# Another order of loads and splits in the opening, the ffn weight rounded in PSUM banks, and FP4 clamps written back into PSUM

## The chip, the cores and the metric

The kernel runs on one core of one Trainium2 chip. The metric is the device time of one execution in microseconds, from before its first to after its last instruction. Engines: PE is TensorE's matmul (PEld its weight load), DVE is VectorE, ACT is ScalarE, POOL is GpSimd, SP is the engine whose queue issues nearly all DMA transfers.

## The reference, cut to what matters

One gated block of a Flamingo type on x of 32 x 128 tokens with 512 features: attention in which every token attends between its own 16 heads, and then a feed forward layer with FP4 rounded weights and activations.

```python
# _layernorm: (x - mean) / sqrt(var + eps), no affine
Q = (layernorm(x) @ Wq.T + bq).reshape(b, s, 16, 32)
K, V = (ctx @ Wk.T + bk), (ctx @ Wv.T + bv)           # both reshaped alike
weight = softmax(einsum('bshd,bsgd->bshg', Q, K))     # 16 x 16 for each token
attn = einsum('bshg,bsgd->bshd', weight, V)
x = x + tanh(g_xattn) * (attn @ Wo.T + bo)
# ffn: quantize_nvfp4 of the weight and of layernorm(x), blocks of 16:
#   bs_q = e4m3(amax of the block / (6 * tensor_scale));  xq = round_e2m1(x / (bs_q * tensor_scale))
#   the weight's tensor_scale is its largest absolute value / (448 * 6)
out = einsum('mbk,nbk->mn', xq * xs, wq * ws) * output_scale + bias
x = x + tanh(g_ffn) * out
```

## The kernel before

**Tiles.** 32 tiles of 128 tokens (t = 0 to 31), each 128 partitions x 512 features of f32. The engines run as five programs written by hand, one per engine, which meet in semaphores only. Each engine has an opening (a list of calls in a fixed order) and then `step(i)` for i = 0 to 34, in which the stages of several tiles are interleaved: step i holds scores, softmax and attention of tile i, the projections of K, Q and V of tile i + 1, the output projection of tile i - 1, quantisation of tile i - 2 and feed forward of tile i - 3. The order inside an engine is fixed by the order of the calls; there is no planner.

**Projections.** f32 matmuls are made of three passes in fp32r: each operand is split in a high part (ScalarE's copy to fp32r, `high_w`, `high_x`, `high_ctx`, `high_o`) and a low part (operand minus high part, `low_w` on VectorE, `low_x` and `low_ctx` on GpSimd, `low_o` on VectorE). A projection is twelve matmuls of 512 columns (lines 922 to 924). The four weights are loaded and split in halves of 128 x 1024. Wq and Wo share the buffer `wraw[0]`, Wk and the ffn weight `wraw[1]`, Wv `wraw[2]`, which holds intermediates of the ffn weight afterwards. Wq is centred first: PE takes the mean of its rows into bank b_oT (`mean_q`), VectorE subtracts it (`centre_w`, line 637).

**From K and Q to scores.** VectorE transposes K (`K_T`, line 651) and Q (`Q_T`, line 657) by heads, GpSimd adds the biases (`bias_K`, line 289; `bias_Q`, line 293), SP spreads K over a block diagonal tile KBD in four DMAs (`spread_K`). KBD and PBD are zeroed by GpSimd at the start. VectorE takes the maximum and the difference of the scores (`scores_max`), ScalarE the exponential, VectorE the sum (`exp_sum`), GpSimd normalises (`normalise_P`, line 302), VectorE transposes (`P_T`, line 678), SP spreads P into PBD (`spread_P`). PE attends (line 992), VectorE transposes the heads (`heads_T`), PE transposes to features (`transpose_o`).

**The ffn weight.** It is loaded into `wraw[1]` once Wk is split. VectorE takes the block maxima (`weight_max`), PE transposes the row maxima and broadcasts the one maximum (`weight_max_rows`, `weight_max_all`, both in step 0), VectorE makes the block scales in eleven small dependent instructions (`weight_scales`, lines 778 to 788). Then for each of four quarters a of 128 x 512: divide by the block scale (`weight_over_scale(a)`, GpSimd, line 342), the rounding step (`weight_steps(a)`, ScalarE, line 508), add and subtract it (`weight_add`, `weight_subtract`, VectorE, lines 792 and 797), two clamps (`weight_clamp`, ScalarE, lines 512 and 514), multiply by the block scale (`weight_dequantise`, VectorE, line 802), transpose on PE (`weight_f`). All of this lives in `wraw[1]` and `wraw[2]` in SBUF and is spread over steps 0 to 2.

**The activations** go the same way in bank b_Y for each tile: `normalise2` writes the bank (line 468), `block_max`, `over_scale`, `steps_of_y`, `add_steps`, `subtract_steps`, then `clamp` (lines 481 and 483) writes the SBUF tile `cl`, and `dequantise` (line 750) reads `cl` and makes `xdq`. `block_scales` runs on GpSimd.

**PE's fillers.** `warm(n, bank)` issues n bf16 matmuls of 512 columns with no other use: ten at the start, some more in the last steps.

Of the kernel before, what the change touches and what calls it, by code (L numbers as in the profile page):

```python
# [5 lines left out]
F32 = mybir.dt.float32  # L6
# [17 lines left out]
def build(nc, x, x_T, ctx_T, g_xattn, g_ffn, WqT, bq, WkT, bk, WvT, bv, WoT, bo, Wf, bf, x_scale, out):  # L24
# [15 lines left out]
    with ExitStack() as stack:  # L40
# [3 lines left out]
        def sem(name):  # L44
# [42 lines left out]
        cq, cl = sb("cq", [P, D]), sb("cl", [P, D])  # L87
# [4 lines left out]
        b_S, b_KV, b_Q, b_oT, b_O, b_dF, b_PV, b_Y = banks  # L92
        b_dT = b_dF[:, 0:D // 2].bitcast(BF16)
# [15 lines left out]
        bd_zero, wz, wmax_rows, wmax_T, wmax_one, wmax_mm, wscaled, wy_ok, wc_ok, ws_ok, wr_ok, wlow_ok, wcl_ok, wdq_ok, wf_mm, wf_ok = (  # L109
            sem(n) for n in ("bd_zero", "wz", "wmax_rows", "wmax_T", "wmax_one", "wmax_mm", "wscaled", "wy_ok", "wc_ok",  # L110
# [45 lines left out]
        def _(sp):  # L156
# [31 lines left out]
            def spread_P(t):  # L188
                sp.wait_ge(PT_ok, t + 1)
                if valid(t - 1):  # L190
                    sp.wait_ge(PV_mm, t)
                else:
                    sp.wait_ge(bd_zero, 1)
# [4 lines left out]
            def spread_K(t):  # L198
# [3 lines left out]
                else:  # L202
                    sp.wait_ge(bd_zero, 2)
# [32 lines left out]
            load_c(2)  # L236
            load_x(2)
            sp.wait_ge(w_lo[1], 2)
            load_half(3, 0, wraw[0], WoT)
            load_half(3, 1, wraw[0], WoT)  # L240
            spread_K(0)
            load_rows(gbf, bf, gbf_in)
            load_rows(gbo, bo, gbo_in)
# [26 lines left out]
        def _(pool):  # L270
# [68 lines left out]
            def weight_over_scale(a):  # L339
                if a == 0:  # L340
                    pool.wait_ge(wscaled, 1)
                pool.tensor_tensor(blocks(wraw[1][:, a, :]), blocks(wraw[1][:, a, :]),
                                   per_block(wblk[:, 7, NB * a:NB * a + NB]), ALU.mult).then_inc(wy_ok, 1)

            def step(i):
# [18 lines left out]
                if valid(i):  # L364
                    residual(i)
# [766 lines left out]
```

## Time and profile before

| | us |
|---|---|
| median of 3 runs (lowest to highest) | 539.81 (539.22 to 540.14) |
| the profiled execution, its own time | 539.9 |
| its span, first to last instruction | 538.0 |
| busy: PE, DVE, POOL, ACT | 508.7, 467.9, 390.9, 352.3 |
| chain that ended last, share of the span | PE 81%, DVE 9%, issue 3%, ACT 3%, DMA 2%, POOL 1% |

The span is what the trace shows; 1.9 us lie around it. In the forty slices of the page PE is busy at 66768 tenths in the first five and 9 in nearly all that follow; the granted clock of TensorE falls below 9 twice, both times in the first four slices (9798). In a row of the timeline an instruction's start and duration are followed by engine, line of the code, operation, output<-inputs and shapes; the bracket holds the idle time before it and what ended it. Durations contain the time an instruction waits for a port or a buffer once it has been issued.

### The profile page before, as it was taken

To read this page: it belongs to the slowest core of one execution; us is meant where nothing else is said; L and a number is where in the kernel's file an instruction comes from. 1 tells how busy PE (TensorE), PEld (TensorE's weight loads), DVE (VectorE), ACT (ScalarE), POOL (GpSimd) and SP (SyncE) were. 2 spreads that over 40 slices of the span, in tenths; PEclk is the share of its full clock that TensorE was granted. 3 is DMA by queue.
4 is the path that set the end of the run, shared out by engine and by line. 5 is a ranking of instruction groups with operands and counts; after the bars stand their busy time and mean duration, and the time that the engine had idled before them with its cause. 6 is when DMAs were issued, how large, how long until landed. Compare 5 with 4: busy or idle time off the path is not lost.

```text
span 538.0 us, 11703 instructions
## 1 busy us (share of the span) xinstructions
PE 508.7 (95%) x4062; PEld 379.8 (71%) x4062; DVE 467.9 (87%) x793; ACT 352.3 (65%) x857; POOL 390.9 (73%) x425
## 2 busy tenths in 40 slices
PE   6676899999999999999999999999999999999876
PEld 2555677777777777777777777777777777777542
DVE  2789999999899989999989998999998999989954
ACT  2673667677766766667776676666776667666562
POOL 3547575887777777788777787778877778776661
PEclk9798999999999999999999999999999999999999
DMA  7855335555544554555554555455555455443301
GB/s 251 313 145 152 79 91 133 152 148 148 145 126 142 146 145 124 147 148 143 151 142 125 148 139 151 125 147 144 147 152 138 126 151 138 119 118 86 92 29 50
DMA packets 104025, 73.92 MB, mean 137 GB/s; under 512 B 73632, under 2 KB 73632, under 8 KB 103968
## 3 DMA queue, kind: packets, MB, share of 16 engines
q1 hardware_dynamic: 103440, 73.05, 49.8%
q8 instruction: 32, 0.52, 0.5%
q14 instruction: 25, 0.20, 0.2%
q10 hardware_dynamic: 528, 0.13, 0.1%
HBM read 39.60 MB, written 16.78 MB: 105 GB/s over the span
## 4 chain that ended last, share of the span: by engine, by line
PE 81%; DVE 9%; issue 3%; ACT 3%; DMA 2%; POOL 1%; ACTq 0%; POOLq 0%; SPq 0%; DVEq 0%
PE bank L922 20%; PE bank L924 20%; PE bank L923 20%; PE bank L979 5%; PE bank L992 5%; PE bank L916 5%; PE bank L1022 5%; DMA wraw<-in_L_xattn_Wq 2%; DVE wraw L792 1%; DVE WTl_o L609 1%; DVE wblk L762 1%; DVE wraw L637 0%; POOL R L315 0%; DVE wraw L797 0%; DVE QA L657 0%
## 5 line engine op out<-in xcount | busy, mean ns | idle before, releaser
L337 POOL TENSOR_TENSOR R<-fs,R 128x512 f32<-128x512 f32 x31 | 40.4, 1304 | 82.0 <-ACT fs L502 82.0
L922 PE MATMUL bank<-WTh_k,cTh 128*128 128x512 f32 x128 | 54.5, 426 | 4.6 <-DVE WTl_k L609 4.6
L922 PE MATMUL bank<-WTh_v,cTh 128*128 128x512 f32 x128 | 56.1, 438 | 0.0
L481 ACT ACTIVATE cl<-bank 128x512 f32<-128x512 f32 x32 | 19.1, 597 | 56.1 <-DVE bank L743 56.1
L293 POOL TENSOR_TENSOR QA<-QA,bqA 128x512 f32<-128x512 f32 x32 | 54.1, 1690 | 1.7 <-DVE QA L657 1.7
L657 DVE STREAM_TRANSPOSE QA<-qN 128x512 f32<-128x512 f32 x32 | 34.7, 1084 | 21.6 <-ACT qN L439 21.5
L922 PE MATMUL bank<-WTh_o,oTh 128*128 128x512 f32 x128 | 50.8, 396 | 2.3 <-DVE oTl L688 2.3
L923 PE MATMUL bank<-WTl_k,cTh 128*128 128x512 f32 x128 | 51.5, 403 | 0.0
L924 PE MATMUL bank<-WTh_k,cTl 128*128 128x512 f32 x128 | 51.4, 401 | 0.0
L750 DVE SCALAR_TENSOR_TENSOR xdq<-cl,blk 128x512 bf16<-128x512 f32 x32 | 49.9, 1559 | 1.3 <-ACT cl L483 1.3
L922 PE MATMUL bank<-WTh_q,xTh 128*128 128x512 f32 x128 | 50.8, 397 | 0.0
L923 PE MATMUL bank<-WTl_q,xTh 128*128 128x512 f32 x128 | 50.6, 396 | 0.0
L923 PE MATMUL bank<-WTl_v,cTh 128*128 128x512 f32 x128 | 50.6, 396 | 0.0
L924 PE MATMUL bank<-WTh_v,cTl 128*128 128x512 f32 x128 | 50.6, 395 | 0.0
L924 PE MATMUL bank<-WTh_q,xTl 128*128 128x512 f32 x128 | 50.5, 395 | 0.0
L283 POOL TENSOR_TENSOR cTl<-cin,cTh 128x512 fp32r<-128x512 f32 x32 | 42.8, 1339 | 10.6 <-ACT cTh L405 10.6
L924 PE MATMUL bank<-WTh_o,oTl 128*128 128x512 f32 x128 | 50.1, 391 | 0.0
L923 PE MATMUL bank<-WTl_o,oTh 128*128 128x512 f32 x128 | 49.8, 389 | 0.0
L298 POOL TENSOR_TENSOR xTl<-xin,xTh 128x512 fp32r<-128x512 f32 x32 | 42.6, 1330 | 3.5 <-ACT xTh L412 3.5
L289 POOL TENSOR_TENSOR KA<-KA,bkA 128x512 f32<-128x512 f32 x32 | 42.2, 1319 | 3.1 <-DVE KA L651 3.1
L439 ACT ACTIVATE qN<-bank,ln 128x512 f32<-128x512 f32 x32 | 22.0, 688 | 33.3 <-PE bank L924 33.2
L315 POOL TENSOR_TENSOR R<-R,gbf 128x512 f32<-128x512 f32 x32 | 41.4, 1295 | 0.0
(139 smaller groups left out, 1437.6 us busy)
## 6 DMA issues: line engine op xcount, KB each, us to landing
R<-in_x SPq DMA_DIRECT2D x32, 256.0 KB, 4.2
cin<-in_ctx SPq DMA_DIRECT2D x32, 256.0 KB, 3.0
xin<-in_x_T SPq DMA_DIRECT2D x32, 256.0 KB, 3.0
KBD<-KA SPq DMA_DIRECT2D x128, 64.0 KB, 2.0
v_scratch<-vN SPq DMA_DIRECT2D x32, 256.0 KB, 2.0
VV<-v_scratch SPq DMA_DIRECT2D x32, 256.0 KB, 3.4
out<-R SPq DMA_DIRECT2D x32, 256.0 KB, 4.9
PBD<-PT SPq DMA_DIRECT2D x126, 64.0 KB, 2.0
```

The source lines that it names most:

```text
L283: pool.tensor_tensor(cTl[:, s, :], cin[:, s, :], cTh[:, s, :].bitcast(F32), ALU.subtract).then_inc(cT_lo, 1)
L289: pool.tensor_tensor(tokens(KA[:, :]), tokens(KA[:, :]), per_token(bkA[:, :]), ALU.add).then_inc(Kb_ok, 1)
L293: pool.tensor_tensor(tokens(QA[:, :]), tokens(QA[:, :]), per_token(bqA[:, :]), ALU.add).then_inc(Qb_ok, 1)
L298: pool.tensor_tensor(xTl[:, s, :], xin[:, s, :], xTh[:, s, :].bitcast(F32), ALU.subtract).then_inc(xT_lo, 1)
L315: pool.tensor_tensor(R[:, t % RING, :], R[:, t % RING, :], gbf[:, :], ALU.add).then_inc(x1b_ok, 1)
L337: pool.tensor_tensor(R[:, t % RING, :], fs[:, :], R[:, t % RING, :], ALU.add).then_inc(out_ok, 1)
L657: dve.transpose(by_token(QA[:, :]), heads(qN[:, :])).then_inc(QA_ok, 1)
L750: dve.scalar_tensor_tensor(out=blocks(xdq[:, :]), in0=blocks(cl[:, :]), scalar=F4_MAX, in1=per_block(blk[:, 5, :]), op0=ALU.subtract, op1= ...
L916: last = pe.transpose(bank[:, P * k:P * k + P], src[:, P * k:P * k + P], eye[:, :])
L922: pe.matmul(bank[:, :], h_, WTh[i][:, k, :], start=(k == 0), stop=False)
L923: pe.matmul(bank[:, :], h_, WTl[i][:, k, :], start=False, stop=False)
L924: last = pe.matmul(bank[:, :], l_, WTh[i][:, k, :], start=False, stop=(k == KC - 1))
```

## The change

Five things are changed at once.

1. **Loads.** x[0] (for the statistics of the first layer norm) is loaded behind Wq, both halves of Wk, c(0) and x_T(0) instead of third. c(1), x(1), x[1] and the bias of V change places. c(2) comes between the halves of Wo, x(2) behind `spread_K(0)`, and gbo ahead of gbf. KBD is zeroed before PBD, both ahead of GpSimd's first split.
2. **Splits.** GpSimd instead of VectorE makes the low parts of Wk's first half, of Wv and of Wo. VectorE keeps Wk's second half and Wq, and does `centre_w` ahead of them. On ScalarE the mask is kept early and the order of the high parts follows.
3. **The ffn weight.** Dividing by the block scales moves from GpSimd to VectorE, straight behind `weight_scales`, which itself moves ahead of `exp_sum(0)`, `K_T(1)` and `P_T(0)`. The four quarters live in the banks b_oT, b_O, b_Y and b_dF until they are clamped: `weight_steps`, `weight_add`, `weight_subtract` and the first clamp read or write the bank. All but the last parts come earlier in steps 0 and 1. PE waits for the clamps (`wlow_ok`) before its first use of these banks.
4. **Fillers.** Twelve fillers stand between `mean_q` and `project_K(0)`; `first_mask` goes ahead of `mean_q`.
5. **Clamps.** `clamp` writes both results back into b_Y, `dequantise` reads b_Y, and `cl` is gone. `normalise2(t)` waits for `xdq_ok` of tile t - 1 instead of `low_ok`.

```diff
@@ SP
             load_half(1, 0, wraw[0], WqT)
             load_half(0, 0, wraw[1], WkT)
-            load_r(0)
             load_half(1, 1, wraw[0], WqT)
             load_c(0)
             load_half(0, 1, wraw[1], WkT)
+            load_x(0)
+            load_r(0)
             load_half(2, 0, wraw[2], WvT)
-            load_x(0)
-            load_c(1)
-            load_r(1)
             sp.dma_start(bkA[:, :], bk).then_inc(bqk_in, 16)
             sp.dma_start(bqA[:, :], bq).then_inc(bqk_in, 16)
+            load_c(1)
             load_half(2, 1, wraw[2], WvT)
+            load_x(1)
             load_rows(bvB, bv, bv_in)
-            load_x(1)
-            sp.wait_ge(w_lo[0], 2)
+            load_r(1)
+            sp.wait_ge(w_lo[0], 1)
+            sp.wait_ge(wk_lo, 1)
...
@@ GpSimd
-            def weight_over_scale(a):
...
+            def low_w(i, half, raw, signal):
+                k = slice(2 * half, 2 * half + 2)
+                pool.wait_ge(w_hi[i], half + 1)
+                pool.tensor_tensor(WTl[i][:, k, :], raw[:, k, :], WTh[i][:, k, :].bitcast(F32),
+                                   ALU.subtract).then_inc(signal, 1)
...
                 if valid(i):
                     residual(i)
+                if i == 0:
+                    low_w(3, 0, wraw[0], w_lo[3])
+                    low_w(3, 1, wraw[0], w_lo[3])
...
+            pool.memset(KBD[:, :, :], 0.0).then_inc(bd_zero, 1)
             pool.memset(PBD[:, :, :], 0.0).then_inc(bd_zero, 1)
+            low_w(0, 0, wraw[1], wk_lo)
             low_ctx(0)
-            pool.memset(KBD[:, :, :], 0.0).then_inc(bd_zero, 1)
             low_x(0)
+            low_w(2, 0, wraw[2], w_lo[2])
+            low_w(2, 1, wraw[2], w_lo[2])
+            bias_K(0)
             low_ctx(1)
-            bias_K(0)
             bias_Q(0)
+            low_x(1)
             low_ctx(2)
-            low_x(1)
@@ ScalarE
                 if valid(t - 1):
-                    act.wait_ge(low_ok, t)
+                    act.wait_ge(xdq_ok, t)
...
             def clamp(t):
                 act.wait_ge(r_ok, t + 1)
-                if valid(t - 1):
-                    act.wait_ge(xdq_ok, t)
-                act.activation(cl[:, :], b_Y[:, :], ACT.Relu, bias=F4_MAX).then_inc(low_ok, 1)
+                act.activation(b_Y[:, :], b_Y[:, :], ACT.Relu, bias=F4_MAX).then_inc(low_ok, 1)
                 act.wait_ge(low_ok, t + 1)
-                act.activation(cl[:, :], cl[:, :], ACT.Relu, bias=2 * F4_MAX, scale=-1.0).then_inc(cl_ok, 1)
+                act.activation(b_Y[:, :], b_Y[:, :], ACT.Relu, bias=2 * F4_MAX, scale=-1.0).then_inc(cl_ok, 1)
...
@@ VectorE
+            def weight_over_scale(a):
+                dve.tensor_tensor(blocks(wbank[a][:, :]), blocks(wraw[1][:, a, :]),
+                                  per_block(wb(7)[:, NB * a:NB * a + NB]), ALU.mult).then_inc(wy_ok, 1)
...
             def weight_add(a):
                 dve.wait_ge(wc_ok, a + 1)
-                dve.scalar_tensor_tensor(out=wraw[1][:, a, :], in0=wraw[2][:, a, :], scalar=B4, in1=wraw[1][:, a, :],
+                dve.scalar_tensor_tensor(out=wbank[a][:, :], in0=wraw[2][:, a, :], scalar=B4, in1=wbank[a][:, :],
                                          op0=ALU.max, op1=ALU.add).then_inc(ws_ok, 1)
...
             masks()
             ln1_stats(0)
             ln1_mean(0)
-            low_w(0, 0, wraw[1])
+            centre_w()
+            low_w(0, 1, wraw[1])
+            low_w(1, 0, wraw[0])
+            low_w(1, 1, wraw[0])
             ln1_var(0)
-            centre_w()
-            low_w(1, 0, wraw[0])
-            low_w(0, 1, wraw[1])
             scales()
-            low_w(1, 1, wraw[0])
             ln1_stats(1)
-            low_w(2, 0, wraw[2])
             K_T(0)
-            low_w(2, 1, wraw[2])
+            ln1_mean(1)
+            weight_max(0)
             Q_T(0)
-            ln1_mean(1)
             V_out(0)
-            weight_max()
+            weight_max(1)
+            weight_max_rows()
@@ PE
+            first_mask()
             mean_q()
-            first_mask()
+            warm(12, b_PV)
             project_K(0)
```

VectorE's list in the new order, from the scores of tile 0 to P of tile 1 (w: a quarter of the ffn weight):

```
scores_max(0)  weight_max_one  weight_scales  ln1_var(1)  exp_sum(0)  K_T(1)  P_T(0)
over_scale w0  gbo  over_scale w1  Q_T(1)  over_scale w2  add w0  ln1_stats(2)  over_scale w3  ln1_mean(2)
subtract w0  add w1  V_out(1)  heads_T(0)  subtract w1  gbf
add w2  scores_max(1)  low_o(0)  add w3  subtract w2  ln1_var(2)  exp_sum(1)  K_T(2)  P_T(1)
```

## Rows read from the trace of the kernel before

**Rows 1.** the stretches: us, busy us of each engine (instructions), PEclk, DMA share, GB/s

```profile
30.74:97.27 66.53, 57.72 (x480) 44.25 (x480) 63.32 (x107) 41.92 (x99) 44.03 (x41) 0.97 0.49 124
...
37.95:59.06 21.11, 16.86 (x124) 13.38 (x123) 20.47 (x33) 10.78 (x24) 13.05 (x10) 0.92 0.47 113
...
97.34:112.31 14.97, 14.97 (x128) 11.47 (x132) 13.61 (x24) 10.38 (x27) 11.88 (x14) 1.00 0.58 154
```

**Rows 2.** timeline of TensorE: start us, us, engine, line, operation, idle before

```profile
17.91 0.79 PE L922 MATMUL bank<-WTh_k,cTh 128*128 128x512 f32 x1 [4.64 <-DVE WTl_k L609]
...
30.74 1.08 PE L979 MATMUL bank<-KBD,QA 128*32 128x128 f32 x32 [1.41 <-DMA KBD<-KA]
...
33.28 0.47 PE L922 MATMUL bank<-WTh_k,cTh 128*128 128x512 f32 x1
...
47.81 1.89 PE L979 MATMUL bank<-KBD,QA 128*32 128x128 f32 x32 [3.15 <-POOL QA L293]
...
65.70 1.08 PE L979 MATMUL bank<-KBD,QA 128*32 128x128 f32 x32
...
97.27 1.08 PE L979 MATMUL bank<-KBD,QA 128*32 128x128 f32 x32
```

**Rows 3.** timeline of VectorE in the opening

```profile
9.73 0.69 DVE L626 BATCH_NORM_STATS2 ln<-R 128x6 f32<-128x512 f32 x1 [7.64 <-DMA R<-in_x]
...
13.09 2.48 DVE L637 TENSOR_TENSOR wraw<-wraw,bank 128x512 f32<-128x512 f32 x4 [1.28 <-PE bank L939]
...
16.64 1.22 DVE L609 TENSOR_TENSOR WTl_k<-wraw,WTh_k 128x1024 fp32r<-128x1024 f32 x1
```

**Rows 4.** timeline of the SP queue, Wk's second half

```profile
4.83 0.78 SPq L216 DMA_DIRECT2D wraw<-in_L_xattn_Wk  x1
```

**Rows 5.** DMA issues of 4.8 to 5.6 us: count, KB each, us to landing

```profile
wraw<-in_L_xattn_Wk SPq DMA_DIRECT2D x1, 512.0 KB, 8.1
```

**Rows 6.** timeline of GpSimd

```profile
24.66 2.06 POOL L289 TENSOR_TENSOR KA<-KA,bkA 128x512 f32<-128x512 f32 x1 [1.91 <-DVE KA L651]
...
94.00 1.29 POOL L337 TENSOR_TENSOR R<-fs,R 128x512 f32<-128x512 f32 x1 [1.58 <-ACT fs L502]
...
95.25 1.73 POOL L293 TENSOR_TENSOR QA<-QA,bqA 128x512 f32<-128x512 f32 x1
```

**Rows 7.** timeline of VectorE, scales, P_T and dequantise

```profile
37.30 0.70 DVE L678 STREAM_TRANSPOSE PT<-probs 128x512 f32<-128x512 f32 x1
...
37.92 0.12 DVE L778 TENSOR_SCALAR wst<-bank 128x1 f32<-128x1 f32 x1
...
40.61 0.95 DVE L788 RECIPROCAL wblk<-wblk 128x128 f32<-128x128 f32 x1
...
58.35 0.71 DVE L678 STREAM_TRANSPOSE PT<-probs 128x512 f32<-128x512 f32 x1 [0.23 <-POOL probs L302]
...
94.17 1.68 DVE L750 SCALAR_TENSOR_TENSOR xdq<-cl,blk 128x512 bf16<-128x512 f32 x1
```

**Rows 8.** two lines of code: ns min/median/max, first and last start us

```profile
L750 DVE SCALAR_TENSOR_TENSOR xdq<-cl,blk x32: 691/1674/1679, 80.3 to 531.1; 128x512 bf16<-128x512 f32 x32
...
L738 DVE SCALAR_TENSOR_TENSOR bank<-cq,bank x32: 659/674/697, 75.6 to 528.3; 128x512 f32<-128x512 f32 x32
```

**Rows 9.** groups by line and form: busy us, mean ns, idle before

```profile
L818 DVE TENSOR_SCALAR gbo<-gbo,tg 128x512 f32<-128x512 f32 x1 | 1.3, 1275 | 0.0
...
L818 DVE TENSOR_SCALAR gbf<-gbf,tg 128x512 f32<-128x512 f32 x1 | 0.5, 477 | 0.0
...
L483 ACT ACTIVATE cl<-cl 128x512 f32<-128x512 f32 x32 | 20.2, 631 | 1.0
...
L447 ACT ACTIVATE bank<-maskS 128x512 f32<-128x512 f32 x31 | 18.1, 583 | 0.0
...
L468 ACT ACTIVATE bank<-R,ln 128x512 f32<-128x512 f32 x32 | 25.0, 783 | 1.1
```

**Rows 10.** timeline of ScalarE, normalise2's write

```profile
96.38 0.78 ACT L468 ACTIVATE bank<-R,ln 128x512 f32<-128x512 f32 x1
```

More of the change, by code:

```diff
@@ L108, in build @@
         mean_mm, centred = sem("mean_mm"), sem("centred")
[L109 to L110 removed]
+        bd_zero, wz, wmax_rows, wmax_T, wmax_one, wmax_mm, wk_lo, wy_ok, wc_ok, ws_ok, wr_ok, wlow_ok, wcl_ok, wdq_ok, wf_mm, wf_ok = (
+            sem(n) for n in ("bd_zero", "wz", "wmax_rows", "wmax_T", "wmax_one", "wmax_mm", "wk_lo", "wy_ok", "wc_ok",
                              "ws_ok", "wr_ok", "wlow_ok", "wcl_ok", "wdq_ok", "wf_mm", "wf_ok"))
@@ L507, in weight_steps @@
                     act.wait_ge(w_lo[2], 2)
-                act.activation(wraw[2][:, a, :], wraw[1][:, a, :], ACT.Abs, scale=A4).then_inc(wc_ok, 1)
+                act.activation(wraw[2][:, a, :], wbank[a][:, :], ACT.Abs, scale=A4).then_inc(wc_ok, 1)
             def weight_clamp(a):
                 act.wait_ge(wr_ok, a + 1)
-                act.activation(wraw[2][:, a, :], wraw[1][:, a, :], ACT.Relu, bias=F4_MAX).then_inc(wlow_ok, 1)
+                act.activation(wraw[2][:, a, :], wbank[a][:, :], ACT.Relu, bias=F4_MAX).then_inc(wlow_ok, 1)
                 act.wait_ge(wlow_ok, a + 1)
@@ L540, in step @@
                     newton1(i + 1)
+                if i == 0:
+                    high_w(3, 1, wraw[0])
+                if i == 1:
+                    weight_clamp(2)
                 if valid(i - 3):
@@ L756, in wb, with weight_max, weight_max_rows @@
                 return wblk[:, k, :]
-            def weight_max():
-                for a in range(KC):
-                    if a % 2 == 0:
-                        dve.wait_ge(w_in[4][a // 2], 16)
+            def weight_max(half):
+                dve.wait_ge(w_in[4][half], 16)
+                for a in (2 * half, 2 * half + 1):
                     chain(dve.tensor_reduce(wb(0)[:, NB * a:NB * a + NB], blocks(wraw[1][:, a, :]), AX_X, ALU.max,
                                             apply_absolute_value=True))
+            def weight_max_rows():
                 dve.tensor_reduce(wst[:, 0:1], wb(0), AX_X, ALU.max).then_inc(wmax_rows, 1)
@@ L862, in step @@
                     dequantise(i - 2)
+                if i == 0:
+                    weight_over_scale(2)
+                    weight_add(0)
                 if valid(i + 2):
@@ L1000, in transpose_o @@
                     pe.wait_ge(oT_lo, t)
+                else:
+                    pe.wait_ge(wlow_ok, 1)
                 transposes(b_oT, oN, ident, oT_mm)
@@ L1005, in project_o @@
                     pe.wait_ge(w_lo[3], 2)
+                    pe.wait_ge(wlow_ok, 2)
                 pe.wait_ge(oT_lo, t + 1)
@@ L1027, in weight_f @@
                 pe.wait_ge(wdq_ok, a + 1)
+                if a == 0:
+                    pe.wait_ge(wlow_ok, KC)
                 if a == 2:
```

107 lines of the change are left out of this document (45 added, 62 removed).

## The prediction

> **What bounds the kernel now.** I read the chain of waits by engine first (its shares stand in the table above: four fifths are PE), then the stretches, then TensorE's timeline, then the engines beside it. From scores(4) on each tile costs 14.97 us in which PE has no idle time; before that, from scores(0) to scores(4), 66.53 us pass and PE works in 57.72 of them, while DVE works in 63.32 [rows 1]. So a change can pay only ahead of scores(4) at 97.27 and in the tail, where nothing is left to fill PE. The milestones are K(0) at 17.91, scores(0) at 30.74, K(1) at 33.28, scores(1) at 47.81, scores(2) at 65.70 and scores(4) at 97.27 [rows 2]. Four tiles need 4 x 14.97 = 59.9 us less what tile 0 and 1 lack; from scores(2) to scores(4) it was 31.57 instead of 29.94. Everything after scores(4) moves with it.
>
> **Up to K(0).** x[0] for the statistics is loaded third now and arrives at 9.73; centring Wq begins at 13.09 [rows 3]. In the new order it is behind Wq, Wk, c(0) and x_T(0): as many bytes as lie ahead of Wk's second half now plus one tile. That half is issued at 4.83 and lands 8.1 later, at 12.9 [rows 4, 5]; a 256 KB tile more, at the 0.6 to 0.7 us by which landings follow one another, makes 13.6. DVE takes its statistics ahead of the centring, so the centring starts at 13.6 + 0.7 + 0.15 = 14.45, lasts 2.48 [rows 3] and ends at 16.9; Wk's second low half (1.15 to 1.22 long) makes K(0) start at 18.1, against 17.91. Twelve fillers of 0.22 us end near 15.0 and stand in front of nobody; I price them at nothing. K(0)'s first matmul shows 0.79 now and K(1)'s 0.47: the slow and the fast of the two levels, at which 512 columns take 0.427 (1.2 GHz) and 0.213 (2.4 GHz). If the fillers hold the fast one, the twelve matmuls of K(0) end some 2.3 us sooner; the next paragraph says why no one uses that.
>
> **Up to scores(0).** It waits for KBD, which waits for the bias on K by POOL: that starts at 24.66, takes 2.06 and scores(0) comes 4.0 after its end [rows 6, 2]. In the new order POOL first splits both halves of Wv. ScalarE can round the first at 18.0, when Wq is centred and rounded, so POOL starts at 19.05. The trace has no 128x1024 subtraction on POOL; twice the 128x512 one of 1.29 [rows 6] less a start gives 2.4 to 2.5. Two of them, with 0 to 1.1 us behind DVE's own split of Wq, end at 24.9; the bias takes 1.3 without company, to 26.2; scores(0) at 30.3 (bounds 29.3, if POOL is quicker, and 31.5). I take 30.4, 0.3 sooner, whether K(0) ran at the slow or the fast clock.
>
> **Step 0.** DVE has the maxima of the ffn weight before scores(0) ends, so K(1) starts right behind it, at 31.6 instead of 33.28. The gain is given back by an order. The eleven scale instructions (37.92 to 41.56, 3.64 us) stand behind K(1)'s transpose and P_T(0) now [rows 7]; in the new order they are ahead of exp_sum(0), K_T(1) and P_T(0), and they wait for PE's broadcast of the maximum, which stands behind all twelve matmuls of K(1). DVE idles from 33.0 to 34.6, runs the scales to 38.25, exp_sum to 39.2, POOL normalises to 40.3, and P_T(0) ends at 41.0. It ends at 38.0 now. Plus 3.0.
>
> **From P_T(0) to P_T(1), DVE's list.** Now 38.0 to 59.05: 21.1 us, in which DVE is busy 20.47 [rows 1, 7]. A part of busy is waiting. The rows at 94 us show it: POOL's op holds from 94.00 to 95.29, DVE's two-input op "runs" 1.68 from 94.17 and ends 0.56 after POOL, and POOL's next one, begun at 95.25, takes 1.73 and ends 1.13 after DVE [rows 6, 7]. So an instruction of DVE with two SBUF tensors and one of POOL never overlap. L750 takes 0.69 alone and 1.67 beside POOL; L738, whose second tensor is in PSUM, takes 0.66 to 0.70 in all 32 places, with POOL busy beside it or not [rows 8]. The scalings of the bias rows, SBUF tensors without a second tensor, belong to the first kind: gbf took 0.48 while POOL was idle, gbo 1.27 beside it [rows 9]. The GPSIMD Engine Reference of the Trainium skill, section Key points, states that the two engines share their SBUF interfaces and contend where DVE has two SBUF inputs or works in a two-port mode. By its first half alone gbo and gbf would never wait and the sum would come out 2.6 us lower, at rival 1; by the whole of it they wait, as gbo did.
> By that I count what DVE itself needs in this list. Now: scales 3.6, split of Wo 2.2, gbo 0.4, two adds, two subtracts and one dequantise at 0.62, and the tile work (three transposes of about 1, P_T and heads at 0.7, statistics, V, low_o, maximum and difference, exp_sum) some 7.8: 17.0, so 4.1 are lock waits. New: no scales and no split (moved ahead, and to POOL); four products with the block scales on DVE, 0.6 each; gbo and gbf 0.4 each; three adds and three subtracts and no dequantise; the rest as before: 15.1. The adds and subtracts write and read a PSUM bank, so only six instructions of this list (four products, gbo, gbf) can wait. For each: nothing, if POOL is between two of its own; up to 1.3 behind a 128x512 op; up to 2.4 behind a half of Wo, which POOL now has twice, just where the fourth product and gbf stand. Walked through in order I get 0.6, 1.3, 0, 0, 1.2 and 1.3 to 1.7, in all 4.4 to 4.8; bounds 2.4 and 7.2 (the fourth product and gbf each behind a whole half). I take 4.4, near the 4.1 of now. P_T(1) ends at 41.0 + 19.5 = 60.5, 1.45 later than now.
>
> **scores(2) to scores(4).** P_T(1)'s end releases the spreading of P and, behind it on SP's queue, of K, and scores(2) comes 6.65 after it [rows 7, 2]: 67.15. The wait for the dequantised block 1 ends at about the same time. What was left over for step 2 (a subtraction and two dequantisations ahead of P_T(2)) has shrunk to one, and heads_T(1) is ready when scores(2) ends, so of the 1.6 us lost there now I leave 0.1: scores(4) at 67.15 + 29.94 + 0.1 = 97.2. Minus 0.1 against 97.27. The new waits of PE, on wlow_ok, are met: the clamps of block 0 and 1 follow DVE's subtractions within 1.4 us and transpose of o(0) waits for heads_T(0), later than both.
>
> **Steady state.** The FP4 clamps write to the bank instead of cl. DVE's dequantise then has one SBUF tensor, 0.69 instead of 1.67 by [rows 8], and gives back 1 us a step on an engine busy 13.61 of 14.97 [rows 1]. Nobody on PE waits for it, so nothing. The new wait of normalise2 on xdq_ok ends with the dequantise, at 95.85 [rows 7] even at its long form; the write to the bank begins at 96.38 [rows 10].
>
> **Tail.** For the last three tiles the two clamps are on the path: L483, the second, takes 0.63, and L481, the first, a little less [rows 9]. No row goes from PSUM to PSUM; the bounds are 0.58 (the mask, SBUF to PSUM) and 0.78 (L468, which also has pointers). By the nearest, 0.58: 0.05 a tile for the second and hardly anything for the first, 0.15 in all; by the far one the tail would be 1 us longer.
>
> **Sum.** The profiled execution took 539.9 (span 538.0). Minus 0.1 and 0.15 is 539.65; the median of three is 0.09 below that execution, so 539.6. A difference under 0.2%, about 1.1 us, can't be told from none here.
>
> **Rivals.**
> 1. Faster: the lock waits come out at their low end, 2.4, because DVE gets in ahead of POOL's halves. P_T(1) at 58.5, scores(2) at 65.1, scores(4) at 95.4 with 0.3 of stalls: 537.9 or 537.8. For: DVE's own work in the list shrinks by 1.9, and eight adds and subtracts leave SBUF. Against: POOL gets 5 us more to do in just this stretch.
> 2. Slower: both halves of Wo's split catch DVE. Lock waits 7.2, scores(2) at 69.95, scores(4) near 100.0, 542.3. It decides from the point where POOL has begun a half before the fourth product or gbf is issued. For: POOL's halves stand in its order right behind residual(0), where the fourth product is due. Against: it takes two bad draws in a row.
> 3. The clock. Between scores(1) and transpose of o(0) PE would idle 3 us, and likewise before K(0). Now PE idles 3.15 before 47.81 and 4.64 before 17.91, and both times the matmuls then run at half speed, 1.2 GHz (the 32 of scores(1) take 1.89, those of scores(0), after 1.41 of idle, 1.08) [rows 2]. If it falls, up to 14 matmuls of K(2) and Q(2) take 0.43 instead of 0.23, 2.8 us, of which DVE's lateness covers all but about 0.5: 540.1, within the same band. TensorE: Matmul & The Clock Gate of the Trainium skill, under Why this matters, says that idle gaps above about 3 us cost the clock. By it alone the fillers ahead of K would just fail, with the same sum.
> 4. The clamps in the bank lengthen a steady step by 0.05 or more: 541.3. Nothing in the profile speaks for it.
>
> **Chances.** The forecast 0.41, rival 1 0.32, rival 2 0.20, rival 3 0.03, rival 4 0.04. Faster by over 0.2%: 0.33; within: 0.43; slower: 0.24. The forecast's own range is 538.8 to 540.7; the range that holds 8 in 10 runs into both neighbours, 537.2 to 542.0.
>
> **What would show it.** Centring starts at 14.4 and not before x[0] has landed; scores(0) at 30.4; DVE idle for 1.6 us ahead of the scales; P_T(0) ending near 41; four products of which some take 0.7 and some over 1.2; L750 at 0.69 in all 32 places; 14.97 a tile from scores(4). I am wrong if P_T(0) is not late, if POOL's halves take much else than 2.5, if PE's idle time moves beyond scores(4), or if the steady step changes.

## The result, and the profile after

| | before | after |
|---|---|---|
| median of 7 runs, us (lowest to highest) | 539.85 (539.22 to 540.94) | 536.79 (535.80 to 538.61) |
| ratio after to before, 95% interval | | 0.9949 (0.9928 to 0.9970) |
| profiled execution, its span | 539.9, 538.0 | 538.32, 536.4 |

The change makes the kernel 0.5% faster; the forecast of 539.6 and its lower end of 537.2 are both above the median. The seven times of the changed kernel are not spread evenly: 535.80, 536.07, 536.07, 536.79, 538.30, 538.32, 538.61. The profile fell on one of the upper group. The same kernel, run and profiled once more (`after_again`), gave 535.95, of the lower group, so each group has a profile. Of the twelve runs of this kernel so far, nine lie between 535.80 and 536.79 and three at 538.30 or above.

The stretches of the changed kernel, lower group (us; busy us of each engine with its instructions; granted clock, DMA share, GB/s):

```profile
29.49:93.54 64.05, 56.78 (x478) 43.79 (x480) 58.05 (x107) 41.06 (x98) 41.63 (x39) 0.97 0.53 135
40.27:56.99 16.72, 12.07 (x104) 9.48 (x103) 16.42 (x27) 10.21 (x22) 13.58 (x9) 0.90 0.48 126
93.54:108.51 14.97, 14.90 (x125) 11.48 (x124) 12.85 (x24) 10.38 (x27) 11.43 (x14) 1.00 0.54 147
```

They answer [rows 1]. A tile from scores(4) on costs 14.97 us as before; but for some 0.2 us in the tail the whole gain is ahead of scores(4). From scores(0) to scores(4) it is 64.05 us instead of 66.53, and VectorE (the third busy figure) works 58.05 in it instead of 63.32. The middle stretch, from the instruction behind P_T(0) to the one behind P_T(1), is 16.72 us and VectorE is busy 16.42: its list is still what sets the time there.

TensorE's timeline in the upper group, against [rows 2]:

```profile
29.60 1.08 PE L982 MATMUL bank<-KBD,QA 128*32 128x128 f32 x32 [1.46 <-DMA KBD<-KA]
...
46.98 1.08 PE L982 MATMUL bank<-KBD,QA 128*32 128x128 f32 x32 [1.55 <-DMA KBD<-KA]
...
66.24 1.08 PE L982 MATMUL bank<-KBD,QA 128*32 128x128 f32 x32
80.91 1.08 PE L982 MATMUL bank<-KBD,QA 128*32 128x128 f32 x32
95.88 1.08 PE L982 MATMUL bank<-KBD,QA 128*32 128x128 f32 x32
```

and in the lower group:

```profile
29.49 1.08 PE L982 MATMUL bank<-KBD,QA 128*32 128x128 f32 x32 [1.67 <-DMA KBD<-KA]
...
63.90 1.08 PE L982 MATMUL bank<-KBD,QA 128*32 128x128 f32 x32
78.57 1.08 PE L982 MATMUL bank<-KBD,QA 128*32 128x128 f32 x32
93.54 1.08 PE L982 MATMUL bank<-KBD,QA 128*32 128x128 f32 x32
```

Both begin alike (29.60 and 29.49) and differ by 2.34 at scores(2) and at scores(4); their times differ by 2.37. So nearly all that parts them lies between scores(0) and scores(2). VectorE in the upper group:

```profile
39.74 0.71 DVE L674 STREAM_TRANSPOSE PT<-probs 128x512 f32<-128x512 f32 x1 [0.26 <-POOL probs L304]
40.38 1.13 DVE L788 TENSOR_TENSOR bank<-wraw,wblk 128x512 f32<-128x512 f32 x1
41.42 1.50 DVE L819 TENSOR_SCALAR gbo<-gbo,tg 128x512 f32<-128x512 f32 x1
42.84 0.69 DVE L788 TENSOR_TENSOR bank<-wraw,wblk 128x512 f32<-128x512 f32 x1
...
44.36 0.73 DVE L788 TENSOR_TENSOR bank<-wraw,wblk 128x512 f32<-128x512 f32 x1
...
46.19 1.80 DVE L788 TENSOR_TENSOR bank<-wraw,wblk 128x512 f32<-128x512 f32 x1
...
50.98 1.90 DVE L819 TENSOR_SCALAR gbf<-gbf,tg 128x512 f32<-128x512 f32 x1
...
58.70 0.71 DVE L674 STREAM_TRANSPOSE PT<-probs 128x512 f32<-128x512 f32 x1 [0.24 <-POOL probs L304]
```

and in the lower one:

```profile
39.63 0.71 DVE L674 STREAM_TRANSPOSE PT<-probs 128x512 f32<-128x512 f32 x1 [0.26 <-POOL probs L304]
...
46.09 0.68 DVE L788 TENSOR_TENSOR bank<-wraw,wblk 128x512 f32<-128x512 f32 x1
...
49.75 0.79 DVE L819 TENSOR_SCALAR gbf<-gbf,tg 128x512 f32<-128x512 f32 x1
...
56.36 0.71 DVE L674 STREAM_TRANSPOSE PT<-probs 128x512 f32<-128x512 f32 x1 [0.23 <-POOL probs L304]
```

Two instructions differ: the fourth product (1.80 against 0.68) and gbf (1.90 against 0.79), 2.2 us together. POOL beside them, upper group (L311 is residual(0); L344 is Wo's split, its two halves in one row, and the row below gives their shortest, median and longest ns and the starts of the two):

```profile
46.17 1.26 POOL L311 TENSOR_TENSOR R<-R,gbo 128x512 f32<-128x512 f32 x1
47.39 5.20 POOL L344 TENSOR_TENSOR WTl_o<-wraw,WTh_o 128x1024 fp32r<-128x1024 f32 x2
...
L344 POOL TENSOR_TENSOR WTl_o<-wraw,WTh_o x2: 2395/2614/2832, 47.4 to 50.2; 128x1024 fp32r<-128x1024 f32 x2
```

and lower group:

```profile
46.07 1.84 POOL L311 TENSOR_TENSOR R<-R,gbo 128x512 f32<-128x512 f32 x1
47.87 4.93 POOL L344 TENSOR_TENSOR WTl_o<-wraw,WTh_o 128x1024 fp32r<-128x1024 f32 x2
...
L344 POOL TENSOR_TENSOR WTl_o<-wraw,WTh_o x2: 2381/2484/2587, 47.9 to 50.2; 128x1024 fp32r<-128x1024 f32 x2
```

residual(0) and the fourth product start 0.02 us apart in both. In one, POOL has its 1.26 undisturbed and VectorE's product is 1.1 longer; in the other the product has its 0.68 and POOL's addition is 0.58 longer. Whoever has the way into SBUF first makes the other wait. What follows hangs on it: in the upper group gbf is issued 1.2 us later, at 50.98, when the second half of Wo's split has been running for 0.8 us, and it ends behind that half; in the lower it is issued at 49.75, half a microsecond before the first half ends, and gets in between the two halves.

### The profile page after: what moved, and what is told of

Read it like the earlier page. It is cut to its first block, busy times and chain, and to the rows that moved or that the text cites. A ratio compares the mean times of both kernels' runs of the same rounds, so it can differ in the third digit from the quotient of the medians.

```text
span 536.4 us, 11668 instructions
## 1 busy us (share of the span) xinstructions
PE 508.1 (95%) x4043; PEld 380.3 (71%) x4074; DVE 444.0 (83%) x792; ACT 352.0 (66%) x857; POOL 383.2 (71%) x426
## 3 DMA queue, kind: packets, MB, share of 16 engines
q1 hardware_dynamic: 103440, 73.05, 49.8%
## 4 chain that ended last, share of the span: by engine, by line
PE 82%; DVE 7%; issue 3%; POOL 3%; DMA 2%; ACT 2%; SPq 1%; ACTq 0%; POOLq 0%; DVEq 0%
PE bank L924 20%; PE bank L926 20%; PE bank L925 20%; PE bank L982 6%; PE bank L995 5%; PE bank L918 5%; PE bank L1028 4%; DMA R<-in_x 1%; POOL WTl_v L344 1%; DVE bank L788 1%; POOL probs L304 1%; SPq L217 1%; POOL R L317 0%; DVE bank L798 0%; DVE bank L793 0%
## 5 line engine op out<-in xcount | busy, mean ns | idle before, releaser
L479 ACT ACTIVATE bank<-bank 128x512 f32<-128x512 f32 x32 | 18.6, 582 | 56.1 <-DVE bank L739 56.1
L926 PE MATMUL bank<-WTh_o,oTl 128*128 128x512 f32 x128 | 50.1, 391 | 0.0
L925 PE MATMUL bank<-WTl_o,oTh 128*128 128x512 f32 x128 | 49.8, 389 | 0.0
L295 POOL TENSOR_TENSOR QA<-QA,bqA 128x512 f32<-128x512 f32 x32 | 41.8, 1305 | 4.1 <-DVE QA L653 4.1
L304 POOL TENSOR_TENSOR probs<-probs,srec 128x512 f32<-128x512 f32 x32 | 33.7, 1052 | 13.4 <-DVE srec L668 13.4
L285 POOL TENSOR_TENSOR cTl<-cin,cTh 128x512 fp32r<-128x512 f32 x32 | 41.6, 1299 | 0.0
L311 POOL TENSOR_TENSOR R<-R,gbo 128x512 f32<-128x512 f32 x32 | 41.3, 1291 | 0.0
```

The source lines that it names most:

```text
L285: pool.tensor_tensor(cTl[:, s, :], cin[:, s, :], cTh[:, s, :].bitcast(F32), ALU.subtract).then_inc(cT_lo, 1)
L295: pool.tensor_tensor(tokens(QA[:, :]), tokens(QA[:, :]), per_token(bqA[:, :]), ALU.add).then_inc(Qb_ok, 1)
L304: pool.tensor_tensor(groups(pr[:, :]), groups(pr[:, :]), srec[:, :].unsqueeze(2).to_broadcast([P, H, PAIR]), ALU.mult).then_inc(pn_ok, 1)
L311: pool.tensor_tensor(R[:, t % RING, :], R[:, t % RING, :], gbo[:, :], ALU.add).then_inc(xb_ok, 1)
L925: pe.matmul(bank[:, :], h_, WTl[i][:, k, :], start=False, stop=False)
L926: last = pe.matmul(bank[:, :], l_, WTh[i][:, k, :], start=False, stop=(k == KC - 1))
```

## The experiments

Four theories were told apart. L: VectorE's list between P_T(0) and P_T(1), with its waits behind POOL, sets the time, and the order of the fourth product and residual(0) (the race, below) parts it in two. Its rivals: the clock, the opening (landings, fillers), and the clamps. Each kernel is the changed one with the edit shown, unless it says otherwise; a time is the median of four to six runs where no other number is given. `...` stands for lines left out.

**`after_again`**: no edit.

> The changed kernel unedited, for a second profile and more times. Its times so far fall in two groups, near 536.1 (535.8 to 536.8) and near 538.4. Theory C (clock): the groups differ in how often TensorE's granted clock falls in the opening; a profile of the lower group shows fewer slow stretches than the three of the first profile (in K(0), in V(1), from the transpose of o(0)), and scores(4) near 93.7 instead of 95.88. Theory L (lock order or arrival): the clock is as low as before, but a product, gbf or a DMA landing comes at another moment, and P_T(1) ends at 57 to 58 instead of 59.4. Median of both: 536.8 within 1.0.

536.03 us (535.95 to 536.63), ratio 0.9933 (0.9921 to 0.9945); the traces are those above. The clock does not part the groups. In the two profiles it is low (1.2 GHz) in different places, 19.1 to 22.5, 39.6 to 43.0 and 49.8 to 53.3 us in the upper and 17.9 to 21.3 and 48.6 to 52.0 in the lower, and yet their P_T(0) and scores(1) stay within 0.13 us of each other. And `r0_third` below, with no low clock at all in its first 70 us, and `opening_alone`, where it is low from 45.6 to 52.5, both have the short product (0.68 and 0.69) and the short list.

**`clamps_alone`**: the kernel before, with part 5 of the change alone.

```diff
-                act.activation(cl[:, :], b_Y[:, :], ACT.Relu, bias=F4_MAX)
+                act.activation(b_Y[:, :], b_Y[:, :], ACT.Relu, bias=F4_MAX)
...
```

> The kernel before with the clamps in the bank alone. By the prediction: 0.15 below the kernel before, DVE's dequantise at 0.69 in all 32 places, DVE's busy time 30 us lower, scores(4) unmoved. Rival: DVE's freed microsecond a step pays, in the opening (steps 2 and 3) or because POOL's biases run sooner: 0.8 to 1.5 below. Rival 4 of the prediction: each step longer, slower than before by over 1.

539.56 (11 runs, 539.02 to 541.04), ratio 0.9995 (0.9985 to 1.0006): no difference that can be told. VectorE is busy 446.2 us in it instead of 467.9: 22 us less (30 expected), of no use where VectorE is not what others wait for.

**`opening_alone`**: the changed kernel with its clamps back in `cl`.

```diff
-                act.activation(b_Y[:, :], b_Y[:, :], ACT.Relu, bias=F4_MAX)
+                act.activation(cl[:, :], b_Y[:, :], ACT.Relu, bias=F4_MAX)
...
```

> The changed kernel with its clamps in cl as before. If the clamps are worth 0.2 it takes 0.2 more than the changed kernel, 537.0; if they carry a third or more of the gain, 537.8 or above. Together with clamps_alone it says whether the two parts add up.

536.36 (536.27 to 536.93), 0.9938 (0.9925 to 0.9952), scores(4) at 93.77. The gain is that of parts 1 to 4. The splits that moved to POOL (part 2) were not tried by themselves.

**`no_fillers`**

```diff
-            warm(12, b_PV)
```

> The changed kernel without the twelve fillers ahead of K(0). By the prediction the fillers buy nothing because scores(0) hangs on POOL's split of Wv: same time within 0.3 and scores(0) at 29.6. Rival: K(0) at the slow clock ends 1.2 us or more later, K_T(0) with it, and scores(0) slips behind 30.3, total 537.5 or more.

537.04 (536.48 to 538.49), 0.9953 (0.9939 to 0.9966). scores(0) at 29.82, 0.2 to 0.3 late. The interval overlaps that of the changed kernel. The profile, of 538.49, has the long product (1.79) and belongs to the upper group; there scores(4) is 0.22 and the time 0.17 later than in the changed kernel's. The other four runs lie at 536.48 to 537.18, against 535.80 to 536.79 for the nine lower ones. So the profile prices the fillers at some tenths; by the lower runs it could be up to 1 us, and that isn't settled.

**`prod3_early`** and **`prod3_late`**: the fourth product ahead of `ln1_stats(2)`, or behind `ln1_mean(2)`.

```diff
+                if i == 0:
+                    weight_over_scale(3)      # early: here
                 if valid(i + 2):
                     ln1_stats(i + 2)
-                if i == 0:
-                    weight_over_scale(3)
                 if valid(i + 2):
                     ln1_mean(i + 2)           # late: behind this
```

> The changed kernel with the fourth product of the ffn weight 0.6 us earlier on VectorE, ahead of ln1_stats(2). Theory L (the two groups of times come from who takes the shared SBUF access first at 46.1, the fourth product or GpSimd's residual(0), which start 0.02 us apart): the product wins in every execution, takes 0.7, all times lie in one group near 536.0 and scores(2) near 63.9. Theory C (clock): the groups stay, 535.9 and 538.4, as the clock's phase is not touched.

538.41 (538.16 to 539.01), 0.9966 (0.9952 to 0.9979). The expectation failed: the product, now 0.7 us earlier, waited behind bias_Q (1.17), and gbf, issued at 50.34, took 2.41 behind the second half of Wo's split, which had begun at 50.1.

> The same product 0.1 us later, behind ln1_mean(2). Theory L: it loses every time, takes 1.7 to 1.8, gbf behind it waits too, all times near 538.4 and scores(2) near 66.2. Theory C: two groups as before. The other way: if it loses yet the time stays at 536.0, gbf and not the product is what costs.

538.34 (12 runs, 538.11 to 540.13), 0.9973 (0.9962 to 0.9984). The product, issued 0.23 us behind residual(0), took 1.59, gbf 1.94. With the product surely behind it not one of 12 runs is in the lower group; among the 12 of the changed kernel three were at 538.3 or above.

**`gbf_early`**: gbf directly behind gbo, where POOL works on a 128x512 tile that both wait for anyway.

```diff
                     gated(gbo, gbo_in, tg[:, 0:1], gbo_ok)
+                    gated(gbf, gbf_in, tg[:, 1:2], gbf_ok)
                     weight_over_scale(1)
...
                     weight_subtract(1)
-                    gated(gbf, gbf_in, tg[:, 1:2], gbf_ok)
```

> The changed kernel with gbf scaled right behind gbo (both at 41 to 43) instead of behind weight_subtract(1) at 50.3. After prod3_early theory L is narrowed: what splits the times is gbf. Issued before GpSimd begins the second half of Wo's split (near 50.2) it takes 0.8, behind it 1.9 to 2.4. Then here no run is near 538.4: all lie at 535.7 to 536.3 in one group, and scores(2) near 63.7. If the fourth product alone (lost or won) splits them, two groups stay.

536.94 (12 runs, 535.72 to 540.13), 0.9952 (0.9935 to 0.9969). One group was expected and a wide spread came: in the profiled run (537.66) the product began at 46.55, residual(0) at 46.53, and the product took 1.80. Moving gbf did away with its wait and left the other race as it was.

**`allq`**: all four products and both gated rows ahead of Q's transpose, so that nothing of VectorE's that reads SBUF twice or in the manner of gbf stands beside residual(0) or Wo's split.

```diff
                     weight_over_scale(0)
                     gated(gbo, gbo_in, tg[:, 0:1], gbo_ok)
+                    gated(gbf, gbf_in, tg[:, 1:2], gbf_ok)
                     weight_over_scale(1)
+                    weight_over_scale(2)
+                    weight_over_scale(3)
...
                 if valid(i + 1):
                     Q_T(i + 1)
...
-                    weight_over_scale(2)
...
-                    weight_over_scale(3)
...
-                    gated(gbf, gbf_in, tg[:, 1:2], gbf_ok)
```

> The changed kernel with all four products (L788) and both gated rows (L819) ahead of the transpose of Q for pair 1, so that POOL's residual(0) (L311) and Wo's split (L344) meet no VectorE instruction that reads two SBUF operands. Theory (the fourth product against residual(0) is what parts the times into two groups): one group, all runs within 0.3 us of each other, no product over 0.8 us once POOL's low_x(2) is past, scores(2) 64.2, scores(4) 93.8, time 536.1. Rival (something else in the run parts them, such as the clock or when a transfer lands): runs near 536.0 and near 538.4 both remain. A second rival: bias_Q(1), residual(0) and scores(1) are 1.3 us later since Q's transpose is, and VectorE waits for them ahead of its second maximum: scores(2) 65 or later, time above 537.

536.64 (6 runs, 535.94 to 537.82), 0.9938 (0.9924 to 0.9952); P_T(1) at 56.34. No run is at 538.3 or above, as theory L has it, but six runs are few for that: with a quarter of the runs up there, as in the changed kernel, six in a row would miss it about once in six times. In the profile the list between the two P_T is as long as in the lower group. That all runs would lie within 0.3 us was wrong. What spreads six runs over 1.9 us is not known: the profile (535.95) shows the lowest of them only.

**`ffn_in_sbuf`**: the quarters of the ffn weight in SBUF again, all else as changed.

```diff
-        wbank = (b_oT, b_O, b_Y, b_dF)
+        wbank = [wraw[1][:, a, :] for a in range(KC)]
```

> The changed kernel with the four quarters of the ffn weight in SBUF (wraw[1]) instead of four banks, all orders kept. By the lock reading its adds and subtracts then have two SBUF tensors and can wait for GpSimd: six such ones stand ahead of P_T(1), three or four of them beside a half of Wo's split of 2.4, so 2 to 4 us of waiting come back and the total is 538 to 540. Rival: PSUM only saves ScalarE's and VectorE's access, 0.3 in all: 536.3.

543.03 (542.05 to 543.66), ratio 1.0050 (1.0036 to 1.0064): slower than the kernel before, and by more than I had expected. Its VectorE:

```profile
45.80 1.75 DVE L793 SCALAR_TENSOR_TENSOR wraw<-wraw 128x512 f32<-128x512 f32 x1
...
49.26 2.73 DVE L798 SCALAR_TENSOR_TENSOR wraw<-wraw 128x512 f32<-128x512 f32 x1
51.91 2.86 DVE L793 SCALAR_TENSOR_TENSOR wraw<-wraw 128x512 f32<-128x512 f32 x1
...
62.80 0.71 DVE L674 STREAM_TRANSPOSE PT<-probs 128x512 f32<-128x512 f32 x1
```

The halves of Wo's split run here from 48.66 and from 51.4 us. An add or subtract with both tensors in SBUF (L793, L798) waits out the rest of a half, twice in a row. In the changed kernel the same two lines never take over 0.69. The banks are worth 6.2 us in the medians, more than the change gains as a whole.

**`scales_late`**: the scale chain back behind P_T(0), as before the change.

```diff
                 if i == 0:
                     weight_max_one()
-                    weight_scales()
...
                 if i == 0:
+                    weight_scales()
                     weight_over_scale(0)
```

> The changed kernel with weight_scales behind P_T(0), as before the change. The prediction priced its new place at 3.0 us of lateness of P_T(0). If that is right P_T(0) starts near 35 instead of 39.7, VectorE's idle time of 1.7 ahead of the scales is gone, the first product and gbo find GpSimd at rest, P_T(1) comes 1.2 to 2.8 earlier, and the total is 533.5 to 535. Rival: the order is neutral since all of VectorE's work has to be done before P_T(1) anyway: 536.0.

534.66 (534.24 to 536.79), ratio 0.9905 (0.9887 to 0.9924). P_T(0) at 34.83 instead of 39.7, P_T(1) at 54.69 instead of 56.4 to 58.7, scores(4) at 91.91. This is the part of the change that costs: 1.4 us by the medians against `after_again`, 1.7 from profile to profile, both with the short product. The intervals of the two just touch, since two of the six runs are at 536.5 and 536.8.

**`r0_third`**: x[0] loaded third, as before the change.

```diff
             load_half(0, 0, wraw[1], WkT)
+            load_r(0)
             load_half(1, 1, wraw[0], WqT)
```

> The changed kernel with x[0] loaded third, as before the change. The prediction held that x[0] as seventh load delays VectorE's centring and so the splits. With Wq's second half 0.65 later the centring would start at 12.6 instead of 14.0, all splits 1.3 earlier, scores(0) at 28.2 instead of 29.6; the total 534.6 or, if a race about gbf falls the other way, 536.9. Rival: the loads displaced behind it (c(0), Wk, x_T(0), 0.65 each) cost ScalarE and GpSimd what VectorE gains: scores(0) at 29.3 to 29.9.

535.30 (four runs at 535.1 to 535.4, two at 537.1), 0.9926 (0.9910 to 0.9942). scores(0) at 28.65, 0.9 earlier, where 1.3 was expected: POOL's two halves of Wv take 6.13 beside VectorE's splits, and they are the chain. The two groups remain, 1.9 us apart.

**`order3`** and **`order3_r0`**: `scales_late`, gbf beside gbo, and the dequantisation of quarter 0 ahead of the subtraction of quarter 3; the second also has x[0] third.

```diff
+                if i == 1:
+                    weight_dequantise(0)
                 if i == 1:
                     weight_subtract(3)
...
-                if i == 1:
-                    weight_dequantise(0)
```

> Three orders on VectorE mended at once: weight_scales behind P_T(0), gbf beside gbo, weight_dequantise(0) ahead of weight_subtract(3), where it meets a shorter rest of GpSimd's op. From scales_late (534.66, scores(2) at 62.25): minus 0.4 for gbf, minus 0.6 for the dequantise, if P_T(1) and the dequantised block 1 both bound scores(2): 533.7, in one group. Rival: scores(2) is by now held by TensorE's own work at the slow clock, then no more than 0.3: 534.4.

534.39 (533.87 to 536.17), 0.9905 (0.9889 to 0.9920). The 533.7 in one group did not come: it can't be told from `scales_late`, and it is spread over 2.3 us. The profile fell on the 536.17, with the product at 1.80 and a wait of VectorE for TensorE of 0.86 us at L690.

> order3 with x[0] loaded third. If the gain of r0_third adds up, 1.3 below order3: 532.4.

534.06 (533.25 to 534.81), 0.9893 (0.9878 to 0.9907). Loading x[0] third gave 0.3 us and not the 1.3 expected. Here the product is short, and VectorE again waits for TensorE, at L690:

```profile
44.09 0.69 DVE L788 TENSOR_TENSOR bank<-wraw,wblk 128x512 f32<-128x512 f32 x1
...
53.65 0.71 DVE L674 STREAM_TRANSPOSE PT<-probs 128x512 f32<-128x512 f32 x1
54.28 1.19 DVE L803 SCALAR_TENSOR_TENSOR wraw<-wraw,wblk 128x512 bf16<-128x512 f32 x1
...
58.02 0.75 DVE L690 SCALAR_TENSOR_TENSOR R<-bank,tg,R 128x512 f32<-128x512 f32 x1 [0.94 <-PE bank L925]
```

**`order3_r0_warm`**: that, with fillers in TensorE's idle time ahead of scores(1).

```diff
+                if i == 1:
+                    pe.wait_ge(Q_raw, 2)
+                    warm(7, b_Q)
                 if valid(i):
                     scores(i)
```

> The best kernel so far with seven filler matmuls ahead of scores(1), in the 1.7 us in which TensorE waits for POOL. In it the granted clock fell at 44.6 us and came back at 50.5 us, and VectorE waited 0.9 us for o(0). If the clock is what makes o(0) and K(2) late: the low stretch goes or shrinks, scores(1) takes 1.1 us where it took 1.9, O(0) comes 1.5 us earlier, VectorE's wait goes, and the time is 533.2. Rival, as in the kernel without fillers ahead of K: VectorE's list sets the end and the time stays at 534.1.

533.51 (three runs at 533.4 to 533.6, one at 534.91), 0.9879 (0.9863 to 0.9895). The profile fell on the 534.91; there the clock is low from 42.9 to 46.3 us (in the profile without the fillers 44.1 to 51.0), transpose of o(0) takes 0.66 instead of 1.12, and VectorE's wait for TensorE is gone. But the fourth product lost its race (44.00, 1.79), and a VectorE that is 1 us later has less to wait for in any case; and `allq_r0` below shows the clock back at 46.4 and 0.66 for the same transpose without these fillers. So that a fast clock shortens the transpose is seen; that the fillers bring it, and a gain, are not shown: the intervals of the two kernels overlap.

**`allq_r0`**: `order3_r0` with all four products ahead of Q's transpose.

> The best kernel so far (scale chain behind P_T(0), gated rows together, dequantisation of rows 0 ahead of the subtraction of rows 3, x[0] third) with all four products ahead of Q's transpose. The race theory: one group. VectorE is not what sets scores(2) here, TensorE and its slow transpose of o(0) are, and Q's transpose comes 1.3 us later, so scores(1) and o(0) come later too: scores(2) 63.3, time 535.0, slower than the 534.06 of the kernel without the move. The rival, that VectorE's own list still binds: 534.0 or below.

533.99 (532.98 to 534.25), 0.9885 (0.9870 to 0.9901). I expected 535.0, since scores(1) would be late, and it was (45.06 against 44.25), but P_T(1) came at 53.75 against 53.65, VectorE did not wait at L690, and scores(2) came at 60.96 against 62.29. In this profile K(2) ran wholly at the fast level, in that of `order3_r0` half of it at the slow one; whether the edit or the clock made the difference is open. The 532.98 is the lowest time of all. The last three kernels can't be told apart; each beats both the kernel before (by 1.1 to 1.2%) and the changed one (by 0.4 to 0.6%).

## Why the prediction was wrong

The steps of the sum against the two profiles (us; ends of P_T):

| step | predicted | upper, 538.32 | lower, 535.95 |
|---|---|---|---|
| scores(0) | 30.4 | 29.60 | 29.49 |
| P_T(0) ends | 41.0 | 40.45 | 40.34 |
| VectorE's waits behind POOL in the list | 4.4 | 4.05 | 1.8 |
| P_T(1) ends | 60.5 | 59.41 | 57.07 |
| scores(2) | 67.15 | 66.24 | 63.90 |
| scores(2) to scores(4) | 30.04 | 29.64 | 29.64 |
| scores(4) | 97.2 | 95.88 | 93.54 |

The waits are the distances from the start of each of the six instructions to the next start, less 0.6 for a product and 0.4 for gbo and gbf, as in the prediction.

**The step that failed** is the sum of the lock waits. "Walked through in order I get 0.6, 1.3, 0, 0, 1.2 and 1.3 to 1.7": the first four came out at 0.44, 1.02, 0 and 0.05 in both groups. The fifth and sixth are 1.1 and 1.4 in the upper group and 0 and 0.3 in the lower. They hang on one order of arrival, 0.02 us wide, and I gave the late side more chance than the early one. Rival 1 named the other side ("DVE gets in ahead of POOL's halves"), and 9 of the 12 runs of the changed kernel are below 537: it was the likelier. Its sum, 537.8, was still 1.8 us above the lower group, since it carried the errors below and 0.6 too much of waits (2.4 against 1.8). The sentence that puts a sum without waits of gbo and gbf "at rival 1" doesn't follow either: 2.6 off 539.6 is 537.0. `prod3_late` shows the dear side made sure (538.34 in twelve runs). So the waiting itself, instruction by instruction, was foreseen rightly; the term was mis-sized by 2.6 us in the likelier of two cases, and one number was given where two were due.

**Small terms, three of four of one sign.** They are 1.3 us together and alone account for the upper group: 539.65 less 1.32 at scores(4) is 538.33, and it took 538.32.

- The opening, 0.55. x[0] landed at 13.14 (I had 13.6); the end of the row gives the rest:

```profile
13.14 0.69 DVE L622 BATCH_NORM_STATS2 ln<-R 128x6 f32<-128x512 f32 x1 [11.05 <-DMA R<-in_x]
...
13.97 2.45 DVE L633 TENSOR_TENSOR wraw<-wraw,bank 128x512 f32<-128x512 f32 x4
```

 Centring began right behind, at 13.97 (14.45). POOL's halves of Wv ended at 24.31 (24.9). A half beside nobody takes 2.38 (that of Wk), as the bound of twice [rows 6] had it, and 1.0 of the 5.78 for the two is their waiting behind VectorE.
- The list between P_T(0) and P_T(1), 0.54: 0.35 of it waits, the rest own work, 14.9 where I had 15.1. That this came so near is luck. I counted three adds, and the list has four (L793 at 45.01, 48.58, 52.80 and 55.31); and my items add up to 14.7 and not 15.1, or to 15.3 with the fourth.
- P_T(1) to scores(2) took 6.83, not 6.65: 0.18 the other way.
- scores(2) to scores(4), 0.40. I took two steady tiles and 0.1 of stalls. But the step of scores(2) is only 14.67, in both profiles: instead of feed_forward (0.88) TensorE has two of `weight_f` there (0.33 each), which is 0.22 of the 0.30; what the rest is stays open. Before, stalls hid this.

**What was right.** The trade in step 0: VectorE waited 1.70 for the broadcast of the maximum (predicted 1.6), ran the scales from 34.03, and P_T(0) was late by 2.4 (predicted 3.0). `scales_late` undid it and was worth 1.4. The banks: adds and subtracts did not wait, and `ffn_in_sbuf` shows what they would have cost. The contention itself: L746, the dequantisation, takes 0.69 in all 32 places ([rows 8] had 1.67), VectorE is busy 444.0 us instead of 467.9, and no tile is shorter for it. What I had drawn from the GPSIMD Engine Reference of the Trainium skill, section Key points (shared SBUF interfaces), agrees with the traces in both its halves: gbo, without a second tensor, took 1.50 beside POOL and gbf 0.48 in `allq`, where POOL was idle by then. The half that counts two-input instructions alone would be wrong here.

The tail: both clamps show 582 ns from bank to bank; the last dequantisation and L720 stand 1.57 and 1.54 earlier than before, scores(4) 1.39, so the tail gave 0.15, as predicted. In `clamps_alone` that is too little to be told in the times. L479 and L481 are the first and second clamp:

```profile
L479 ACT ACTIVATE bank<-bank 128x512 f32<-128x512 f32 x32 | 18.6, 582 | 56.1 <-DVE bank L739 56.1
L481 ACT ACTIVATE bank<-bank 128x512 f32<-128x512 f32 x32 | 18.6, 582 | 1.0
```

Rival 3, the clock: it fell after the fillers, as feared. In the lower group's TensorE,

```profile
11.75 2.54 PE L931 MATMUL bank<-maskB,maskA 128*128 128x512 bf16 x11
17.52 0.47 PE L924 MATMUL bank<-WTh_k,cTh 128*128 128x512 f32 x1 [3.23 <-issue]
17.83 0.56 PE L925 MATMUL bank<-WTl_k,cTh 128*128 128x512 f32 x1
18.19 0.63 PE L926 MATMUL bank<-WTh_k,cTl 128*128 128x512 f32 x1
18.62 0.63 PE L924 MATMUL bank<-WTh_k,cTh 128*128 128x512 f32 x1
```

3.23 us of idle time lie between fillers (twelve; this view begins behind the first) and K(0), which from its third matmul on shows the slow level (starts 0.43 apart, 1.2 GHz). It cost next to nothing, for POOL's chain to bias_K was longer than K(0) at either level. The sentence of TensorE: Matmul & The Clock Gate in the Trainium skill, section Why this matters, on gaps above about 3 us agrees with this row. It is not the whole of it: in the upper profile the clock also fell at 39.6 and at 49.8 us, and there no gap behind K(0) was longer than 2.55 us, while `r0_third`, with the same 2.54 us of idle time ahead of V(1), where the first of these falls came, shows none. Rivals 2 and 4 did not come: no run of the changed kernel was above 538.61, and the steady tile is 14.97.

Where the 3.9 us of the lower group came from, by milestones against [rows 2, 7]: scores(0) 1.25 earlier; P_T(0) 2.3 later, through the scales; the list from P_T(0)'s end to P_T(1)'s 16.73 instead of 21.06, which turns the loss into 2.0 ahead; scores(2) to scores(4) 1.9 shorter, since fewer of the ffn weight's instructions are left for it; tail about 0.15. What stays open is the spread within the groups: 1.9 us in `allq`, which has no such race left beside residual(0), and `gbf_early`, with runs up to 540.13.

## What to carry to other kernels

Where two engines share a way into SBUF, count a wait as a draw: list what each has in the stretch, and if two arrivals are closer than the traces' own scatter, forecast two times with their chances and not one in the middle. Put the operand of a busy engine's two-input instructions into an idle PSUM bank before anything else is reordered; it was worth 6.2 us here, and without it the other changes together cost 3.2. An instruction that is merely moved can lose as much behind its new neighbour, so look at what it will meet (`prod3_early`). A chain that waits for another engine's broadcast belongs behind the work that others wait for, and milestones must be recounted by what each step really holds (the step of scores(2) was 0.3 us short of a steady one).

## What the runs showed that was not expected

- The side that loses waits for the whole instruction of the other, either way: VectorE's 0.69 became 1.80 behind a 128x512 addition of POOL, 2.86 behind a 128x1024 one, and POOL's 1.26 became 1.84 behind VectorE's 0.68.
- Starts 0.02 us apart, with POOL's row first in both, came out either way; the durations, not the starts, tell who had it. Profiles of both sides of one kernel are 2.4 us apart in time. Ten profiles show this pair 0.02 to 0.03 us apart, and there is no third case: in `after_again`, `opening_alone`, `scales_late`, `r0_third` and `order3_r0` the product takes 0.68 to 0.69 and residual(0) 1.82 to 1.84; in the first profile of the changed kernel, `no_fillers`, `gbf_early`, `order3` and `order3_r0_warm` they take 1.79 to 1.80 and 1.26 to 1.27.
- One product moved 0.7 us earlier (`prod3_early`) had two longer waits than in the lower group for its result: it met bias_Q (1.17 instead of 0.68), and gbf fell behind the boundary between the two halves of the split (2.41 instead of 0.79).
